# One zero fill in flight at a time, row loads moved to SyncE, and a new order at the first expert

**Profile.** The page is one execution under the profiler, slowest core; times in us unless marked ns, Lnnn a source line. Parts: engine busy times, 40 slices in busy tenths (PEclk is TensorE's granted clock), DMA queues, the critical chain, the costliest instruction groups (busy, mean ns, idle before and its releaser), DMA issues. The chain is left out here.

```text
span 2443.7 us, 39942 instructions
## 1 busy us (share of the span) xinstructions
PE 2236.9 (92%) x12059; PEld 1928.6 (79%) x12059; DVE 1271.4 (52%) x2102; ACT 1156.3 (47%) x2486; POOL 1438.7 (59%) x965
## 2 busy tenths in 40 slices
PE   2889999999999999898877989999999889999986
PEld 1678788888878878687765869999998789999864
DVE  8767887877755666857652232222222112222276
ACT  4467767777767767775631123333332223333210
POOL 7877777777755466565724034442549986443175
PEclk9999999999999999999978999999999989999998
DMA  4533345444364556454456134443446665544376
GB/s 121 164 96 113 123 129 163 151 126 125 93 217 149 165 169 194 160 189 151 147 215 242 57 117 150 150 137 126 151 152 205 214 196 183 162 163 147 122 213 200
DMA packets 289987, 381.84 MB, mean 156 GB/s; under 512 B 20357, under 2 KB 187337, under 8 KB 285065
## 3 DMA queue, kind: packets, MB, share of 16 engines
q1 hardware_dynamic: 231368, 252.72, 32.8%
q10 hardware_dynamic: 43072, 76.30, 9.4%
q0 software_dynamic: 15360, 50.34, 6.2%
HBM read 265.78 MB, written 121.63 MB: 159 GB/s over the span
## 5 line engine op out<-in xcount | busy, mean ns | idle before, releaser
L1936 POOL TENSOR_SCALAR we_high<-we_raw 128x1408 fp32r<-128x1408 f32 (+1 forms) x95 | 133.9, 1410 | 402.8 <-PE up_e L641 303.1
L1938 POOL TENSOR_TENSOR we_low<-we_raw,we_high 128x1408 fp32r<-128x1408 f32 (+1 forms) x95 | 314.5, 3310 | 7.9
L2083 DVE TENSOR_TENSOR hT_low<-hT_ps,hT_high 128x256 fp32r<-128x256 f32 x127 | 54.0, 426 | 351.2 <-ACT hT_high L2044 351.2
L2096 DVE TENSOR_TENSOR hidden_e<-silu_e,up_e 128x352 f32<-128x352 f32 x127 | 66.2, 521 | 308.5 <-ACT silu_e L2055 308.5
L2055 ACT ACTIVATE silu_e<-gate_e 128x352 f32<-128x352 f32 x127 | 59.0, 464 | 341.9 <-PE up_e L641 341.9
L641 PE MATMUL gate_e<-we_high,xT_high 128*128 x508 | 177.5, 349 | 21.3 <-POOL we_low L1938 21.3
L2060 ACT ACTIVATE rows_out<-down_e 128x512 f32<-128x512 f32 x127 | 75.9, 597 | 215.7 <-PE down_e L641 214.1
L641 PE MATMUL gate_e<-we_high,xT_low 128*128 x508 | 165.6, 326 | 0.0
L641 PE MATMUL gate_e<-we_low,xT_high 128*128 x508 | 165.3, 325 | 0.0
L641 PE MATMUL up_e<-we_high,xT_high 128*128 x508 | 165.1, 325 | 0.0
L641 PE MATMUL up_e<-we_low,xT_high 128*128 x508 | 163.8, 322 | 0.0
(11 more groups left out here) (356 smaller groups left out, 7348.0 us busy)
## 6 DMA issues: line engine op xcount, KB each, us to landing
rows_early<-slots_in ACTq DMA_DIRECT2D x129, 256.0 KB, 3.2
slots_out<-rows_out ACTq DMA_DIRECT2D x127, 256.0 KB
we_raw<-L_ffn_w_gate SPq DMA_DIRECT2D x32, 704.0 KB, 4.8
we_raw<-L_ffn_w_up SPq DMA_DIRECT2D x32, 704.0 KB, 4.6
w_ring<-L_attn_Wq SPq DMA_DIRECT2D x64, 256.0 KB
q_T<-q_out SPq DMA_DIRECT2D x64, 256.0 KB, 2.5
w_ring<-L_attn_Wk SPq DMA_DIRECT2D x64, 256.0 KB
w_ring<-L_attn_Wv SPq DMA_DIRECT2D x64, 256.0 KB
```

What stands on the lines that cost most here:

```text
L1936: nc.gpsimd.tensor_scalar(wh[:, p, at:to], raw[:, at:to], 1.0, 1.0, ALU.mult, ALU.mult).then_inc(w_hi, 1)
L1938: nc.gpsimd.tensor_tensor(wl[:, p, at:to], raw[:, at:to], wh[:, p, at:to].bitcast(F32), ALU.subtract).then_inc(w_split, 1)
L2096: nc.vector.tensor_tensor(hb[:], sg[:], psu[:], ALU.mult).then_inc(h_done, 1)
```

**Starting point.**

| | before |
|---|---|
| median of 3 runs | 2429.76 us (2421.98 to 2430.31) |
| profiled execution, its own time | 2445.66 us |
| span of the profiled execution | 2443.7 us |
| mean granted clock of TensorE | 0.968 |
| TensorE matmul busy | 2236.9 us (92%) |
| GpSimd busy | 1438.7 us (59%) |
| VectorE busy | 1271.4 us (52%) |
| ScalarE busy | 1156.3 us (47%) |
| DMA, mean over the span | 156 GB/s |

**Task.**

```python
    def _L0_ffn_ref(hidden_states, gate_w, w_gate, w_up, w_down, sw_gate, sw_up, sw_down):
        ...
        sort_idx = jnp.argsort(sel_flat)
        xs = x_exp[sort_idx]
        group_sizes = jnp.bincount(sel_flat, length=E).astype(jnp.int32)
        g = jax.lax.ragged_dot(xs, w_gate, group_sizes)
        u = jax.lax.ragged_dot(xs, w_up, group_sizes)
        d = jax.lax.ragged_dot(jax.nn.silu(g) * u, w_down, group_sizes)
        unsort_idx = jnp.argsort(sort_idx)
        out = d[unsort_idx].reshape(T, K, H)
        expert_out = jnp.sum(out * weights[..., None], axis=1)
        shared = jax.nn.silu(x @ sw_gate) * (x @ sw_up) @ sw_down
        return (expert_out + shared).reshape(B, S, H)
```

**Modification.** Four things change. SyncE waits for the fill before it each time it issues a fill. The shared weights of chunks 4 and 5 are loaded before fills 6 and 16 instead of 8 and 24. SyncE, at its end of this part, loads the rows of the first two blocks, which ScalarE did. In `experts`, VectorE makes the low part of the first block's x before the low part of the first expert's up weights, and TensorE begins the first block's gate products when the gate weights are split and waits for the up weights only ahead of the up products.

```diff
-FILLS_BEFORE = {8: 4, 24: 5}
+FILLS_BEFORE = {6: 4, 16: 5}
...
             for e in range(E):
                 if e in FILLS_BEFORE:
                     load_shared(FILLS_BEFORE[e])
+                sp.wait_ge(filled, 16 * (e + 1))
                 end = sp.value_load(ends[0:1, e:e + 1], min_val=0, max_val=ZERO_ROW - P)
                 sp.dma_start(dr["xs"][bass.ds(end, P), :], zero[:]).then_inc(filled, 16)
             sp.wait_ge(x1_st, 16)
             sp.wait_ge(filled, 16 * (E + 1))
             sp.wait_ge(sent, 16 * TOPK * NT)
+            sp.wait_ge(h_dve, B * (3 - POOL_ITEMS) + 1)
+            sp.wait_ge(x2_done, CHUNKS + KC)
+            for n in range(2):
+                row = sp.value_load(xrow[0:1, n:n + 1], min_val=0, max_val=ZERO_ROW)
+                sp.dma_start(f2[:, n, :], dr["xs"][bass.ds(row, P), :]).then_inc(xg_in[n], 16)
...
-            act.wait_ge(sent, 16 * TOPK * NT)
-            act.wait_ge(filled, 16 * (E + 1))
-            act.wait_ge(h_dve, B * (3 - POOL_ITEMS) + 1)
-            act.wait_ge(x2_done, CHUNKS + KC)
-            for n in range(2):
-                row = act.value_load(xrow[0:1, n:n + 1], min_val=0, max_val=ZERO_ROW)
-                act.dma_start(f2[:, n, :], dr["xs"][bass.ds(row, P), :]).then_inc(xg_in[n], 16)
...
                 if t := tile(1):
                     n, p = t[:2]
-                    pe.wait_ge(w_split, len(W_PARTS) * expert_gu)
+                    if n == 0:
+                        pe.wait_ge(w_split, len(W_PARTS) + 2)
+                    else:
+                        pe.wait_ge(w_split, len(W_PARTS) * expert_gu)
                     pe.wait_ge(x_lo, done(n))
                     pe.wait_ge(h_done, done(n - 1))
                     for bank, at in ((psg, 0), (psu, W_UP)):
+                        if n == 0 and bank is psu:
+                            pe.wait_ge(w_split, 2 * len(W_PARTS))
...
             for s in (x_lo, h_done, h_lo):
                 dve.sem_inc(s, CREDIT)
-            dve.wait_ge(part_hi, CHUNKS + KC + 1)
-            nc.vector.tensor_tensor(wl[:, 0, W_UP:W_DOWN], raw[:, W_UP:W_DOWN], wh[:, 0, W_UP:W_DOWN].bitcast(F32),
-                                    ALU.subtract).then_inc(part_lo, 1)
-
...
-            for n in range(NBLK + 2):
+            step(written_out(0, NBLK))
+            dve.wait_ge(part_hi, CHUNKS + KC + 1)
+            nc.vector.tensor_tensor(wl[:, 0, W_UP:W_DOWN], raw[:, W_UP:W_DOWN], wh[:, 0, W_UP:W_DOWN].bitcast(F32),
+                                    ALU.subtract).then_inc(part_lo, 1)
+            for n in range(1, NBLK + 2):
                 step(written_out(n, NBLK))
```

**Forecast.** TensorE's shared products were the bound, the zero fills a second limit: row loads at about 1415, first gate product about 1422 instead of 1435, 13 us less, taken as 12: 2417.5 us, range 2404 to 2433.

**Outcome.** Run time stayed within half a per cent, down by 0.18%.

| | before | after |
|---|---|---|
| median of 20 runs | 2428.4 us (2421.98 to 2436.15) | 2423.61 us (2420.07 to 2427.31) |
| profiled execution, its own time | 2445.66 us | 2423.64 us |
| span of the profiled execution | 2443.7 us | 2421.7 us |

The ratio is 0.9982, 95% interval 0.9974 to 0.999: the changed kernel is 4.8 us faster by the medians, which is clear of noise and under half a per cent. The forecast was 12 us. The two profiled spans are 22.0 us apart, far more than the times. The table shows why the spans can't be compared: 2445.66 us lies above every one of the 20 timed runs of before, while 2423.64 us is the usual time of after.

The account below looks back on a forecast made before the run.

Parts of the forecast that it names:

- the handover to the experts: From row load to first gate product, 8.8 us in the profile; taking x first was to give about 2 us.
- the hole: TensorE busy 1.18 of 17 us in the shared products, 1318.5 to 1335.5 us; 12 to 16 us to be saved.
- a difference of 14 us: Unprofiled runs 14 us shorter than the profiled span; taken as a possibly smaller stall, so 12 us instead of 13.
- The mechanism given for the hole: ScalarE's 25.2 us wait in the shared products: an instruction load stuck behind a DMA backlog of fills, scatters and first-expert weights.
- The fills as a second limit: Thirty-two zero fills from 1301.5 us, 3.0 to 3.5 us each, end near 1410 to 1420; row loads follow.
- The fear of 4.3 us a fill: Fills beside scatters and weight loads end at 1439 us, first gate product 11 us later: 2441 us; slower 0.09.
- The new order: At the first expert, taking x first gives about 2 us, from weights split at 1433.05 to low x at 1435.13.
- The row loads on SyncE: Before the experts, SyncE's row loads follow the fills, at about 1415 us instead of 1426.3; no separate gain claimed.

**Why the forecast of 12 us less was wrong.**

**The measured outcome and its cause.** The kernel became 4.8 us faster (2428.4 to 2423.61 us, ratio 0.9982, interval 0.9974 to 0.999), and the gain comes from the handover to the experts. From the last hidden chunk of the shared expert to the first hidden rows of the experts a usual execution of before took 16.46 us (15.79 in the execution profiled first), the changed kernel takes 12.69 us: 3.8 us less (3.1). The rest of the 4.8 us lies inside the interval, which reaches from 2.4 to 6.3 us. With only the new order at the first expert it took 13.37 us and the kernel measured 0.9986 (0.9976 to 0.9996); with the row loads on SyncE as well, but the fills in a burst, 12.68 us and 0.9983 (0.9972 to 0.9994). One fill in flight alone left the handover at 16.47 us and measured 0.999 (0.9977 to 1.0002), which can't be told from before.

The gain is kept through the experts. The silu of the last row block starts here, in the second trace of before and in that of the changed kernel:

```profile
2294.07 0.46 ACT L2055 ACTIVATE silu_e<-gate_e 128x352 f32<-128x352 f32 x1 [2.47 <-PE up_e L641]
...
2291.67 0.47 ACT L2059 ACTIVATE silu_e<-gate_e 128x352 f32<-128x352 f32 x1 [2.52 <-PE up_e L641]
```

From the last shared hidden chunk to it took 886.5, 887.5 and 888.4 us in the three traces with the old order at the first expert and 883.9, 884.2 and 884.7 us in the three with the new one. What follows took 128.1 to 131.3 us in the first kind and 129.2 to 130.2 us in the second. So two single executions can hide the gain: the spans of these two traces, 2422.5 and 2421.7 us, are only 0.8 us apart.

**The step that failed: the hole taken as a property of the kernel.** The forecast put 12 to 16 us on a hole of 17 us in the shared products, seen in the trace of before, when TensorE was busy 1.18 us between 1318.5 and 1335.5 us. The kernel before, profiled a second time without any edit, was busy 17.00 of these 17 us, and its span was 2422.5 us instead of 2443.7. The hole had put everything behind it some 18.6 us later (the last shared hidden chunk came at 1425.88 us instead of 1406.57, and 0.7 us of that stood ahead of the hole). Taken off 2445.66 us, that leaves 2427.1 us, the middle of the timed runs, and added to the fastest run of before (2420.65 us) it gives 2439 us, more than any of the 67 timed runs of before took (2436.15 at most). So the change had no such hole to take away in its timed runs. The warning was in the numbers at hand: the profiled execution took 2445.66 us, and the timed ones 2421.98 to 2430.31. The forecast noted a difference of 14 us (15.9 when the execution's own time is compared), wrote that the hole might be smaller when timed, and took one microsecond off for it. A hole that costs 17 us or more hardly fits into runs that are 15 to 24 us shorter; taking it out of the sum would have left the handover alone, some 2 us by the forecast's own count. That 2423.61 us lies inside the forecast's range of 2404 to 2433 us owes nothing to the hole.

**The mechanism given for the hole isn't shown.** The forecast held that ScalarE waited 25.2 us for instructions stuck behind a backlog of fills, scatters and weight loads. In the second trace of before the backlog was as large (DMA share 0.99 in the same window, fills again in a burst) and no such wait appeared; two more kernels with the fills in a burst had 1.03 and 1.04 and none either. So the backlog alone doesn't make the hole. Nor were the first expert's weights a part of it, as the forecast had it: they were issued by 1300.4 us, and in the second trace they landed within 4.7 to 8.5 us of their issue. The profile names the release of that wait only as remote, and its record of releases has gaps there: it puts the two activations ahead down to issue, where the second trace has TensorE. The matmuls that ScalarE needed had ended by 1313.7 us. The page "Runtime: NRT & Kernel Launch" of the Trainium skill, section "Instruction fetch mechanics", says that each sequencer fetches its next block of instructions by a DMA queue of its own while it executes the current one; that would allow such a wait. The trace speaks against it: no packet of an instruction queue ran between 1293 and 1339 us, where the second trace has two, while the wait ended at 1334.04. What held ScalarE stays open, a part of the recording itself in it included. Whether one fill in flight would prevent the hole when its cause is there is open as well: of the 35 timed runs of before beside the experiments none was above 2435.76 us, so such a hole is too rare to be counted in a few runs.

**The fills as a second limit: mis-sized, with no effect on the time.** The forecast had them at 3.0 to 3.5 us each, more beside the scatters, ending near 1410 to 1420 us and so setting the start of the experts. They took 3.8 us each beside the scatters but 2.65 us after them, and ended near 1399 us, while the shared products ran to 1406. The mean from the first fill to the end of the last, weight loads included, was 3.05 us, the lower edge of the forecast; the end at 1410 to 1420 would have needed 3.4 us or more. With the fills in a burst the row loads went out 47 us earlier and the handover took the same 12.68 us, so the experts' start did not hang on the fills. Against the first trace the first gate product even came 23.0 us earlier (1435.95 to 1412.97) and not 13, which no timed run shows, for want of the hole. The fear of 4.3 us a fill and a slower kernel didn't come true either. The page "DMA: Bandwidth & Descriptors" of the Trainium skill, section "Anatomy of one DMA — SWDGE (gpsimd) path", fits the time of a DMA of GpSimd's path as about 2.0 us plus its bytes at 436 GB/s. Taken over to a fill of 256 KB, which SyncE issues, that gives an estimate of 2.6 us; the fills of the trace behind the scatters are near it, with 2.65 us.

**The new order: right, and undersized.** The forecast gave 2 us, the time from GpSimd's low gate weights to the low part of x. Alone it was worth 3.1 us to the first hidden rows (16.46 to 13.37), because the second block's transposes, 0.77 us ahead of the first gate product on TensorE, waited for the same operation of VectorE. The forecast read the start of these transposes, 1435.1 us, as that of the gate product, and so left them out:

```profile
1435.18 1.12 PE L2000 MATMUL xT_ps<-ident,rows_early 128*128 128x128 f32 x4 [4.89 <-DVE xT_low L2090]
...
1435.95 0.64 PE L641 MATMUL gate_e<-we_high,xT_high 128*128 x1
```

From the last shared hidden chunk to the first gate product it was 10.07 us in the second trace of before and 7.31 us with the new order alone, 2.8 us less: 2.1 us from the low part of x to GpSimd's low gate weights, as forecast, and 0.7 us of transposes. The last 0.3 us came within the products, 10 of 24 instead of 13 of them at the lower granted clock (0.50).

VectorE's low up weights, 4.59 us in front of the low part of x before, are mostly a wait. In all six traces this subtraction ended 1.47 to 1.49 us after GpSimd's subtraction of the same shape, whether it had begun with it or up to 1.25 us later. So the low part of x, put behind it, was bound to come after GpSimd's low gate weights; put ahead, it took its 0.69 us while GpSimd's subtraction ran.

**The row loads on SyncE: a small gain that the forecast did not count.** It had the row loads only follow the fills. They free ScalarE of 1.47 us of issues behind its last activation. GpSimd, which starts the experts' part only when all engines have left the one before, began 1.19 us after the start of the last shared hidden chunk instead of 2.56 us. Of these 1.4 us the first hidden rows kept 0.7 (13.37 to 12.69): the gate products begin 1.36 us earlier, but 15 of the first block's 24 gate and up products instead of 10 run at a granted clock of 0.50, 0.29 us from one to the next instead of 0.16. By the times alone this part isn't resolved (0.9986 without it and 0.9983 with it, with overlapping intervals).

**What to carry to other kernels.**

Before a wait in a trace enters a sum, compare the profiled execution's own time with the timed runs: where it lies above all of them, its largest hole is the first suspect, and a saving counted on it may not be measured. It is a suspect only: another profiled execution here, at 2435.82 us the slowest of its 12, had no hole in this stretch and had lost its time in several stretches ahead of it. Profile the same kernel twice when one hole carries the forecast; the second trace costs less than any experiment on the cause. At a boundary where one stage's weights and the next one's data are prepared on the same engine, put first what the first product and anything ahead of it in TensorE's program wait for.

**What the runs showed of the hardware.**

- One execution of the kernel before stopped TensorE for 17 us in a stretch where another execution, with the same instructions and a DMA share of 0.99, ran without a gap. DMA engines busy all the time were not enough to stall an engine.
- Executions of nearly the same code drifted apart by 10.8 us in the first 1300 us (an activation at 1296.59 us in one, 1307.43 us in the other), nearly as much as the change was forecast to bring.
- VectorE's subtraction of 128x1408 elements took 4.59 us when it began with GpSimd's on the same shape (1410.62 and 1410.58 us; the same in two more traces), and 3.39 to 3.54 us when it began 1.1 to 1.3 us later. Its end followed GpSimd's: 1415.21 after 1413.73, 1414.31 after 1412.82, 1416.43 after 1414.95, and 1.47 to 1.49 us in the other three traces too. GpSimd's took 3.15 or 3.16 us in all six. A shorter subtraction of VectorE whose input lay in PSUM (the low part of x, 0.69 us) ran beside GpSimd's without such a delay.
